# Two-layer cross-attention and feed-forward network: first attention as one block, with the weight products of the next batch inside its tile steps

### Which function is being tuned?

```python
def _L0_xattn_ref(x, context, tgt_mask, src_mask, Wq, Wk, Wv, Wo, bo):
    q = jnp.einsum('bnc,ec->bne', x, Wq)...; k = jnp.einsum('bmc,ec->bme', context, Wk)...; v = ...
    sim = jnp.einsum('bhid,bhjd->bhij', q, k) * SCALE
    sim = jnp.where(tgt_mask == 0, neg, sim)
    sim = jnp.where(src_mask[:, None, :], sim, neg)
    attn = jax.nn.softmax(sim, axis=-1)
    out = jnp.einsum('bhij,bhjd->bhid', attn, v)...
    return jnp.einsum('bne,oe->bno', out, Wo) + bo

x = x + _L0_xattn_ref(_layernorm(x), ctx_1024, ...)
x = x + _L0_ffn_ref(_layernorm(x), ...)
x = x + _L1_xattn_ref(_layernorm(x), ctx_1024, ...)
x = x + _L1_ffn_ref(_layernorm(x), ...)
```

### Which lines change?

The five blocks become one. Only M of batch 0 is made before the tile steps; VO of batch 0 is made in steps -1 to 1, and M and VO of batch b+1 in the eight steps of batch b: one group of M in each of the first six steps (in the first score bank, once the masked scores have left it), one pair of VO chunks in each of the last five (in the second score bank). M, VO and the mask bias keep two slots. The step loop, before a hardware loop over pairs of tiles with unrolled ends, is unrolled in full. The probabilities are normalised in place in `sx`, and `pn` goes. The loads are reordered, and the weights of keys and values are loaded into the places of the last two batches of x, whose own loads wait until these weights have been used.

```diff
-            M = [place(held_a, "M_" + n, [P, DC, HB, HK], FP32R) for n in ("high", "low")]
-            VO = [place(held_a, "VO_" + n, [P, KC, HB, D], FP32R) for n in ("high", "low")]
+            M = [place(held_a, "M_" + n, [P, DC, SLOTS, HK], FP32R) for n in ("high", "low")]
+            VO = [place(held_a, "VO_" + n, [P, KC, SLOTS, D], FP32R) for n in ("high", "low")]
...
-            with early:
-                products_block(0)
-            tiles_block(0)
-            products_block(1)
-            tiles_block(1)
...
+            def m_groups(t):
+                return [(t // TB + 1, t % TB)] if 0 <= t < (B - 1) * TB and t % TB < NM else []
+            VO_LAG = TB - NV
+            def vo_groups(t):
+                if t < 2:
+                    first = [(0, n) for n in ([0], [1, 2], [3, 4])[t + 1]]
+                else:
+                    first = []
+                later_b = [(t // TB + 1, t % TB - VO_LAG)] if 0 <= t < (B - 1) * TB and t % TB >= VO_LAG else []
+                return first + later_b
+            def m_parts(b, n):
+                c, (p0, p1) = n // len(MG), MG[n % len(MG)]
+                slot = b % SLOTS
+                at = (n % NG if b == 0 else 0) * BANK
+                return ps_s[:, at:at + (p1 - p0) * 2 * NK], [m[:, c, slot, p0 * 2 * NK:p1 * 2 * NK] for m in M]
+            def vo_bank(b, n):
+                return ps_p[:, (n % 3) * BANK:(n % 3 + 1) * BANK] if b == 0 else ps_s[:, BANK:2 * BANK]
+            def run(step):
+                for t in range(-1, T + 3):
+                    step(t)
...
                 def _(pe):
...
                     def scores(t):
                         pe.wait_ge(xT_low, t + 1)
+                        pe.wait_ge(m_out, m_issued(t))
...
+                            if g == 1 and t >= 1:
+                                pe.wait_ge(vo_out, vo_issued(t))
...
                     def step(t):
                         if valid(t - 2):
                             prob_transposes(t - 2)
                         if valid(t):
                             scores(t)
                         if valid(t + 1):
                             transposes(t + 1)
+                        for b, n in m_groups(t):
+                            pe.wait_ge(masked, NG * t + 1)
+                            m_product(b, n)
+                        for b, n in vo_groups(t):
+                            if b:
+                                pe.wait_ge(masked, NG * t + 2)
...
+                            vo_product(b, n)
                         if valid(t - 2):
                             product(t - 2)
...
                 def _(act):
...
                         if valid(t + 1):
                             front(t + 1)
+                        for b, n in m_groups(t):
+                            m_highs(b, n)
                         if valid(t):
                             exps(t, 0)
+                        for b, n in vo_groups(t):
+                            vo_highs(b, n)
...
                 def _(dve):
...
                         if valid(t + 1):
                             low_x(t + 1)
+                        for b, n in m_groups(t):
+                            m_lows(b, n)
+                        for b, n in vo_groups(t):
+                            vo_lows(b, n)
+                        b, r = t // TB + 1, t % TB
+                        if t >= 0 and b < B and r in (2, 6):
+                            masks(b, r // 4)
...
                 def _(pool):
...
                     def norm(t):
                         pool.wait_ge(recip_done, t + 1)
-                        if later(t):
-                            pool.wait_ge(pT_done, 3 * t)
-                        nc.gpsimd.tensor_tensor(by_head(pn[:]), by_head(sx[:, u, :]),
+                        nc.gpsimd.tensor_tensor(by_head(sx[:, t % 2, :]), by_head(sx[:, t % 2, :]),
                                                 rs[:].unsqueeze(2).to_broadcast([P, H, NK]), ALU.mult).then_inc(norm_done, 1)
...
+                        if t >= 0 and b < B and r in (1, 2):
+                            value_blocks(b, (r - 1) * PAIRS // 2, r * PAIRS // 2)
+                        if t >= 0 and b + 1 < B and r == NM:
+                            key_blocks(b + 1)
```

More of the change, by code:

```diff
@@ L159, in build @@
         xn = kept("xn", [P, D])
+        zero = kept("zero", [P, P])
         ld_ctx, ld_src, ld_q, ld_o, ld_bo = (sem(n) for n in ("ld_ctx", "ld_src", "ld_q", "ld_o", "ld_bo"))
@@ L193, in normalise @@
                                            ALU.subtract, ALU.mult)
-        folds = {ph: [sem(f"{ph}_{n}") for n in ("fold_own", "var_done", "rstd_done")] for ph in ("a0", "a1", "b", "c", "d")}
+        folds = {ph: [sem(f"{ph}_{n}") for n in ("fold_own", "var_done", "rstd_done")] for ph in ("a0", "b", "c", "d")}
         MOST, REST = slice(0, T - 2 * EARLY), slice(T - 2 * EARLY, T)
         FIRST_C, REST_C = slice(0, T // 2), slice(T // 2, T)
-        HB, TH = B // 2, T // 2
+        SLOTS = 2
         held_a = ExitStack()
         with held_a:
-            M = [place(held_a, "M_" + n, [P, DC, HB, HK], FP32R) for n in ("high", "low")]
-            VO = [place(held_a, "VO_" + n, [P, KC, HB, D], FP32R) for n in ("high", "low")]
+            M = [place(held_a, "M_" + n, [P, DC, SLOTS, HK], FP32R) for n in ("high", "low")]
+            VO = [place(held_a, "VO_" + n, [P, KC, SLOTS, D], FP32R) for n in ("high", "low")]
             bo0 = place(held_a, "bo0", [P, D])
-            bias_a = place(held_a, "bias_a", [P, T, NK], BF16)
+            bias_a = place(held_a, "bias_a", [P, SLOTS, TB, NK], BF16)
             Wq = place(held_a, "Wq", [P, PAIRS, D])
@@ L213, in build @@
             vT = place(held_a, "vT", [P, PAIRS, B * NK])
-            mask = [place(held_a, f"mask{n}", [P, 2, TB, NK], I32) for n in range(HB)]
+            mask = place(held_a, "mask", [P, 2, TB, NK], I32)
+            keep = place(held_a, "keep", [P, TB, NK], BF16)
             src = place(held_a, "src", [P, B * NK // 4], U32)
@@ L217, in build @@
             own_head = place(held_a, "own_head", [P, 2])
+            BDk = place(held_a, "BDk", [P, PAIRS, 2 * NK])
+            VBASE = [P * sum(pair_window(q)[1] for q in range(p)) for p in range(PAIRS + 1)]
+            BDv = place(held_a, "BDv", [P, VBASE[PAIRS]])
+            sx = place(held_a, "sx", [P, 2, HK])
+            pT = [place(held_a, "pT_" + n, [P, KC, P], FP32R) for n in ("high", "low")]
+            xnT = [place(held_a, "xnT_" + n, [P, DC, P], FP32R) for n in ("high", "low")]
+            mn, sm, rs = (place(held_a, n, [P, H]) for n in ("mn", "sm", "rs"))
+            ps_s = bank(held_a, "a_ps_s", 3)
+            ps_x = bank(held_a, "a_ps_x")
+            ps_p = bank(held_a, "a_ps_p", 3)
+            ps_y = bank(held_a, "a_ps_y")
             kv_done, kv_out, id_zero, head_done = sem("kv_done"), sem("kv_out"), sem("id_zero"), sem("head_done")
@@ L223, in build @@
                 sem(n) for n in ("src_done", "mask_a1", "mask_a2", "mask_c1", "mask_c2"))
-            MG = [(0, 3), (3, 6), (6, 8)]
-            NM, NV = DC * len(MG), KC // 2
             ld_x, ld_mask = ([sem(f"ld_{n}{b}") for b in range(B)] for n in ("x", "mask"))
[L228 to L330, removed]
-                                if b == batches[0]:
-                                    nc.gpsimd.memset(BDv[:], 0.0).then_inc(zeroed, 1)
-                                    pool.wait_ge(zeroed, h + 1)
-                                else:
-                                    pool.wait_ge(vo_done, b * NV)
-                                for p in range(PAIRS):
-                                    o = 2 * NK * p - P * pair_window(p)[0]
-                                    nc.gpsimd.tensor_tensor(
-                                        BDv[:, p, o:o + 2 * NK].rearrange("p (h k) -> p h k", h=2),
-                                        vT[:, p, b * NK:(b + 1) * NK].unsqueeze(1).to_broadcast([P, 2, NK]),
-                                        own_head[:].unsqueeze(2).to_broadcast([P, 2, NK]), ALU.mult).then_inc(values_in, 1)
-                            if h == 0:
-                                root(pool, folds["a0"], 0, slice(0, TH))
-                        @block.tensor
-                        def _(pe):
-                            pe.wait_ge(ld_q, 16)
-                            for b in batches:
-                                pe.wait_ge(keys_in, b + 1)
-                                for n in range(NM):
-                                    if b * NM + n >= NB:
-                                        pe.wait_ge(m_out, b * NM + n - NB + 1)
-                                    c, (p0, p1) = n // len(MG), MG[n % len(MG)]
-                                    for p in range(p0, p1):
-                                        o = (p - p0) * 2 * NK
-                                        mm = nc.tensor.matmul(ps_m[(b * NM + n) % NB][:, o:o + 2 * NK], Wq[:, p, c * P:(c + 1) * P],
```

(115 more changed lines are left out.)

597 lines of the change are left out of this document (372 added, 225 removed).

### What does the profiler show before the change?

One profiled execution on the slowest core, in us unless ns is written; L12 is line 12 of the kernel. 1 busy time (PEld: TensorE's weight loads), 2 busy tenths in 40 slices (PEclk: granted clock), 3 DMA queues, 4 the chain that ended last, 5 costly groups with the idle time before them and its releaser, 6 DMA issues. The chain is left out here.

```text
span 1039.5 us, 21163 instructions
## 1 busy us (share of the span) xinstructions
PE 933.5 (90%) x6150; PEld 844.4 (81%) x6150; DVE 794.8 (76%) x1570; ACT 546.3 (53%) x1861; POOL 362.5 (35%) x307
## 2 busy tenths in 40 slices
PE   7959999886999978674889999999986899999997
PEld 5849999785999976663679999999975788888886
DVE  0867888665777765999867777777777999999985
ACT  3439888545888852223344554555552444444432
POOL 1423333451333334676311001001023545454542
PEclk9979999998999998987989999999997999999999
DMA  9320000000000004000000000000000000000000
GB/s 300 91 50 1 1 0 0 1 2 0 2 0 0 1 8 147 0 0 6 7 1 0 0 0 0 0 0 0 0 2 0 6 21 15 20 15 20 15 21 31
DMA packets 30036, 20.38 MB, mean 20 GB/s; under 512 B 15036, under 2 KB 28716, under 8 KB 29996
## 3 DMA queue, kind: packets, MB, share of 16 engines
q1 hardware_dynamic: 29996, 19.89, 6.6%
HBM read 15.37 MB, written 4.19 MB: 19 GB/s over the span
## 5 line engine op out<-in xcount | busy, mean ns | idle before, releaser
L713 ACT ACTIVATE sx<-sx,mn 128x77 f32<-128x77 f32 x512 | 176.5, 353 | 24.7 <-DVE mn L606 24.7
L668 POOL TENSOR_TENSOR pn<-sx,rs 128x1232 f32<-128x1232 f32 x32 | 72.1, 2253 | 126.6 <-DVE rs L613 126.6
L713 ACT ACTIVATION_READ_ACCUMULATOR sx<-sx,mn 128x1 f32 x512 | 99.1, 194 | 0.0
L1377 POOL TENSOR_TENSOR X<-X,crow 128x256 f32 (+1 forms) x32 | 23.5, 733 | 204.9 <-DVE xn L192 204.9
L1341 POOL TENSOR_TENSOR q_out<-q_grid,q_scale 128x960 f32<-128x960 f32 (+2 forms) x37 | 59.4, 1606 | 82.9 <-DVE q_grid L1331 73.2
L120 PE MATMUL d_ps_g<-wgu_high,xqT_high 128*128 128x512 f32 (+1 forms) x192 | 77.1, 401 | 11.8 <-DVE xqT_low L1689 11.8
L1313 POOL TENSOR_TENSOR q_v<-q_in,q_inv 128x960 f32<-128x960 f32 (+2 forms) x37 | 61.6, 1664 | 54.3 <-DVE q_inv L1306 54.3
L549 PE MATMUL a_ps_y<-VO_high,pT_high 128*128 (+1 forms) x320 | 79.9, 290 | 0.6 <-ACT pT_high L703 0.6
L120 PE MATMUL a_ps_s<-M_high,xnT_high 128*128 (+2 forms) x192 | 72.9, 380 | 6.3 <-DVE xnT_low L578 6.3
L549 PE MATMUL a_ps_y<-VO_low,pT_high 128*128 (+1 forms) x320 | 77.3, 281 | 0.0
L1448 PE MATMUL c_ps_o<-VB,c_pT 128*128 (+4 forms) x640 | 74.2, 272 | 0.0
(11 more groups left out here) (219 smaller groups left out, 2857.5 us busy)
## 6 DMA issues: line engine op xcount, KB each, us to landing
X<-in_x SPq DMA_DIRECT2D x4, 1024.0 KB, 8.8
out<-X SPq DMA_DIRECT2D x32, 128.0 KB, 1.7
wnat<-in_ffn_gu SPq DMA_DIRECT2D x1, 1408.0 KB, 7.6
mask<-in_mask_a SPq DMA_DIRECT2D x4, 308.0 KB, 6.1
mask<-in_mask_c SPq DMA_DIRECT2D x4, 308.0 KB, 6.2
WkT<-in_L_WkT SPq DMA_DIRECT2D x2, 512.0 KB, 5.0
WvT<-in_L_WvT SPq DMA_DIRECT2D x2, 512.0 KB, 6.9
Wq<-in_L_Wq SPq DMA_DIRECT2D x1, 1024.0 KB, 9.9
```

The costliest lines, as they stand in the source:

```text
L668: nc.gpsimd.tensor_tensor(by_head(pn[:]), by_head(sx[:, u, :]), rs[:].unsqueeze(2).to_broadcast([P, H, NK]), ALU.mult).then_inc(norm_done, 1)
L713: op = nc.scalar.activation(s, s, ACT.Exp, bias=mn[:, k:k + 1], scale=-1.0, accum_out=sm[:, k:k + 1])
```

### What were the times without the change?

| what | before |
|---|---|
| median of 3 runs (lowest, highest) | 1047.38 us (1046.83, 1571.25) |
| profiled execution: time, span | 1041.3 us, 1039.5 us |
| TensorE clock granted, mean over the span | 0.952 |
| busy share of the span: PE, PEld, DVE, ACT, POOL | 90%, 81%, 76%, 53%, 35% |
| last product of keys and values on PE ends | 25.45 us |
| PE clock granted from 56.5 to 79 us, from 255 to 290 us | 0.71, 0.92 |

### What was expected?

TensorE was taken to bound steady steps; first scores 33, first 16 tiles 146, other 16 131, weight products 36 and VO 2 end the stage at 348 us, 39 us earlier, giving 1008 us, between 997 and 1026 us.

### Faster or slower?

New time over old: 0.9601, so faster.

| what | after |
|---|---|
| median of 4 runs (lowest, highest) | 1002.41 us (1000.06, 1003.83) |
| before, runs beside it | 1047.11 us median, lowest 1041.28 us |
| ratio after to before | 0.9601, 95% interval 0.9573 to 0.9628 |
| profiled execution: time, span | 1002.45 us, 1000.6 us |
| TensorE clock granted, mean over the span | 0.964 |

The account below looks back on a forecast made before the run.

Parts of the forecast that it names:

- the first attention would end 39 us earlier, at 348 us: First attention: its end moves from 387.0 us to 33 + 146 + 131 + 36 + 2 = 348 us.
- the forecast path: Start of first attention: M of batch 0 starts at 25.5 us, costs 4.4 us, then its last split; first scores at 33 us.
- the weight products of three batches would lie on TensorE's path: Tile steps of the first attention: these products add 3 x (4.4 + 7.5) = 36 us to TensorE's path.
- the bank waits would be met: Steps with weight products: first score bank is masked long before TensorE comes to M; ScalarE and VectorE fit about 10.5 us.
- The stated way to the other side: 24 steps with weight products: VO's split delays next scores, 1.8 us each, 43 us, kernel 1051 us; slower by over 2%: 3%.
- the normalisation in place brings nothing: Steady steps of the first attention: no gain of its own, as TensorE doesn't wait for GpSimd there.
- what the change can remove is time in which TensorE waits around the blocks; the work itself stays: First attention: the gain comes only from TensorE's waits around the blocks, with its work unchanged; stage 39 us earlier.
- VO of batch 0 "mostly hides in the waits of the fill, say 2 us": Pipeline fill of the first attention: VO of batch 0 adds only 2 us to the stage.
- the later stages, forecast to keep their time: Stages after the first attention: they take the same time as before.

### Why was the prediction right, and where it was not?

The main cause of the outcome: TensorE, which bounds the first attention, no longer waits between blocks, and, but for the last drain, no longer runs its matmuls at a low clock after such waits. In the traces the first attention, counted from 25.5 us on, where the last product of keys and values ends in the kernel before, shrinks from 361.5 to 324.4 us; 23 of these 37 us are idle time of TensorE, 13 us are the same matmuls at a granted clock of 0.99 in place of 0.95, and 1 us is M of batch 0, begun that much ahead of 25.5 us. The medians of the whole kernel go from 1047.1 to 1002.4 us; the ratio, without the run of 1571 us, is 0.9601 (0.9573 to 0.9628).

Point by point:

- That the first attention would end 39 us earlier, at 348 us: it ended at 350.0, 37.1 us earlier. The first scores, forecast for 33 us, stood at 32.98, but not by the forecast path: M of batch 0 ended 0.9 us earlier than said (24.37 + 4.64 = 29.0 us), and then TensorE waited 2.6 us for xn of the first tile, which the forecast did not have, and made the first products of VO. That the number was met so closely is luck.
- That the weight products of three batches would lie on TensorE's path with their full 36 us: leaving them out of the steps took 36.7 us off the changed kernel (965.7 us). In the trace the eight steps with the products of one batch are 12.4 us longer than eight plain ones of 8.22 us.
- That the bank waits would be met and the other engines would keep up: with 24 such steps TensorE waits 2.0 us in all for masked scores to leave a bank. The stated way to the other side, a loss of 1.8 us in each of these steps because the split of VO stands behind the exponentials on ScalarE, did not come for the products of batches 1 to 3: no wait for the low part of their VO is in the trace.
- That the normalisation in place brings nothing: with a tile of its own for the normalised probabilities the changed kernel took 1003.4 us, which can't be told from 1002.4. The hardware loop, which the prediction left out of the sum, shows no effect either: the kernel before with its loops unrolled took 1046.0 us, ratio 1.0016 (0.9995 to 1.0037).
- The step that failed is "what the change can remove is time in which TensorE waits around the blocks; the work itself stays". The instructions stayed, their time did not: 13 of the 37 us are shorter matmuls. The sum came out near all the same because it was made of whole stretches of the old trace. That this part is a cost of its own was shown on the kernel before: with 205 needless transposes put into TensorE's waits, ahead of the barriers and in the fills and drains, the mean clock of its first attention was 1.00 in place of 0.95 and the kernel took 1033.7 us, ratio 0.9912 (0.9881 to 0.9943), 8 to 9 us less. So 8 to 9 us are shown for the clock; that the other 4 to 5 of the 13 us were on the path too is not. The Trainium skill's page "TensorE: Matmul & The Clock Gate" says in its part 1, on the clock gate, that "the default state is throttled, and activity releases the throttle"; by that, filling waits with work should raise the clock, and this run agrees with its mean of 1.00 against 0.95.
- A term that was mis-sized: VO of batch 0 "mostly hides in the waits of the fill, say 2 us". From the first scores to the first transposes of probabilities the changed kernel took 18.9 us. With its pipeline drained and filled again at tile 16, the second fill, which has no VO in it, took 13.4 us at the same clock. So VO of batch 0 costs about 5.5 us there; 1.1 and 2.4 us of the fill are TensorE's waits for its low part. This looks like the way to the other side named in the prediction, a split that stands behind the exponentials on ScalarE. The trace says otherwise for the most part: before the wait of 2.4 us the products end at 49.5 us, ScalarE begins to copy the high part at 49.7, and TensorE goes on when VectorE has made the low part, at 51.8. So the wait is the split itself. The eight exponentials ahead of it ended at about the same time as the products and at most kept the first of the two groups from being split sooner. Before the wait of 1.1 us it is the same: products to 40.7 us, copy from 40.9. The higher clock of the fill gave about as much back as VO cost more: the old fill was 16.7 us at 0.74, and 13.3 us with the clock held up. That the two cancel, 3.5 us against 3.4, is luck.
- The predicted 1008 us is 5.6 us above the measured time although the stage gained 2 us less than forecast (the later stages, forecast to keep their time, took 1.8 us less). The 39 us were taken from the first median of 1047.38 us, but the rows came from an execution of 1041.3 us; runs of the kernel before scatter between 1039 and 1047 us. From 1041.3 the same sum gives 1002 us.

Where the gain lies in the stage: one drain and one fill are worth 12 us, for the changed kernel with its pipeline drained and filled at tile 16 took 1014.3 us. A product block cost some 6 to 8 us beyond its products: the kernel before without its second one took 1011.2 us, 30 us less by the medians and 32 by the ratio, where the same two batches cost 24.5 us in the steps. The earlier start gives some 13 us: the first scores come 27.8 us earlier, less 12.2 us for the products of batch 1, now in the steps, and 2.2 us for the longer fill. These three make 31 to 33 of the 37 us. The rest, the barrier and the slow clock behind it that the drained kernel did not have, was not measured alone.

### What carries over to other kernels?

Where the bounding engine runs in blocks with fills and drains, moving its side work into the steps cost the full length of that work here (36.7 us for three batches) and still won the fill, the drain and the waits around the blocks; price each from the pitch of steady steps, as an upper figure (that put one drain with one fill at 15 us, and 12 were measured). Count also what the clock does after each wait: in a fill or a drain ten transposes took up to 2.40 us and at the full clock 1.31, and that part comes back when the waits go, or in part when they are filled with needless matmuls: 205 of them, ahead of the barriers and in the fills and drains, took 8 to 9 us off, while 176 of them, 94 right behind a barrier, brought 0.2% (1040.8 us). Take the base of a sum from the execution whose rows are used, not from another run's time.

### What did the runs show of the hardware?

The same small wait did not always bring the low clock. In the drain of the kernel before without its second product block, TensorE waited 2.31 us and then made its ten transposes in 2.40 us; in the same drain of the kernel before it waited 2.27 us, and in the drained and refilled kernel 2.26 us, and made them in 1.31 us each time:

```profile
202.46 2.40 PE L536 MATMUL a_ps_p<-ident,pn 128*128 128x128 f32 x10 [2.31 <-POOL pn L689]
```

```profile
200.07 1.31 PE L535 MATMUL a_ps_p<-ident,pn 128*128 128x128 f32 x10 [2.27 <-POOL pn L668]
```

```profile
198.52 1.31 PE L512 MATMUL a_ps_p<-ident,sx 128*128 128x128 f32 x10 [2.26 <-POOL sx L412]
```

So the level behind one wait can't be read from that wait's length alone. The low level also came where TensorE had just been at work: in the kernel with the 205 transposes the clock stood at 0.50 from 227 to 229 us with TensorE busy for all of these 2 us; its last wait, of 1.97 us, had ended at 224.67 us, and 34 products took 9.19 us there in place of 7.50. In the kernel before, the same products followed a wait of the same 1.97 us and took 7.50 us. And work added to an engine that waits can shorten a kernel: 205 needless transposes made this one 0.9% faster (0.6 to 1.2% by the interval).
